# A four-layer mixer's last expert layer: chunks of 16, 12 and 4 steps become 12, 12 and 8, and the second is ranked in the tile loop

## The diff under test

The three chunks become 12, 12 and 8 steps, so 31, 31 and 23 tiles instead of 39, 31 and 15. The first chunk is routed one iteration of `layer2` earlier (5 instead of 6). The second chunk's routing, which stood in the last iteration of the recurrence (9), now stands in the tile loop, at tiles 1 to 5; the third's, which stood at tiles 4 to 8, now stands at tiles 6 to 10. The final weights move from tile 14 to tile 16.

```diff
-STEPS3 = [16, 12, 4]
-STEP03 = [0, 16, 28]
+STEPS3 = [12, 12, 8]
+STEP03 = [0, 12, 24]
...
-ROUTE_AT = {(STEP03[c] + STEPS3[c]) // BS + 2: c for c in range(CHUNKS3 - 1)}
+ROUTE_AT = {(STEP03[c] + STEPS3[c]) // BS + 2: c for c in range(1)}
+LATE_ROUTE = {1: 1, 6: 2}
...
-        ONE_BANK = 12
+        ONE_BANK = 14
...
             def logits(b):
-                if b * BS in STEP03:
-                    need(pe, idx3_done, STEP03.index(b * BS))
+                if b * BS == STEP03[1]:
+                    pe.wait_ge(idx3_done, 1)
...
             # PE, the tile loop
-                if n == 6:
-                    counted3(CHUNKS3 - 1)
+                if n - 2 in LATE_ROUTE:
+                    counted3(LATE_ROUTE[n - 2])
...
             # ACT, the tile loop
-                if n == 12:
+                if n == 14:
                     act.wait_ge(centred, 2)
...
             def pick_steps(c):
-                dve.wait_ge(logit_mm, at.stop // BS)
+                dve.wait_ge(logit_mm, NB if c else at.stop // BS)
...
             # DVE, the tile loop
-                if n == 4:
-                    pick_steps(CHUNKS3 - 1)
-                if n == 8:
-                    give_slots(CHUNKS3 - 1)
-                if n == 14:
+                if n in LATE_ROUTE:
+                    pick_steps(LATE_ROUTE[n])
+                if n - 4 in LATE_ROUTE:
+                    give_slots(LATE_ROUTE[n - 4])
+                if n == 16:
                     final_weights()
```

## What the kernel has to compute

```python
x = x + L0_ffn(L0_cond(x, ...))       # top-2 of 8 experts
x = x + L1_ffn(L1_cond(x, ...))       # a long recurrence, then a quantised gated layer
x = x + L2_ffn(L2_cond(x, ...))
x = x + L3_ffn(L3_cond(cond, x, ...)) # what the change touches
# x is 128 rows x 32 steps x 128 features

def L3_cond(h, z, W, b, alpha):       # recurrence over the 32 steps
    for t in range(32):
        gate = sigmoid(h @ Wh.T + z[:, t] @ Wz.T + b)
        h = tanh(h * (1 - alpha) + gate * z[:, t])
        hs[:, t] = h

def L3_ffn(hs, Wg, W1, W2):           # top-2 of 8 experts, with a capacity
    top_v, top_i = top_k(hs @ Wg.T, 2)
    gates = softmax(top_v)
    pos = rank of each (row, step) among those that chose the same expert
    keep = pos < cap
    inp, g = split(rows_of_expert @ W1[e]);  h = gelu(inp) * g
    y = h @ W2[e]
    return sum over the two choices of gates * keep * y
```

## Where the time went without the edit

| what | before |
|---|---|
| median of three runs (lowest to highest) | 828.65 us (828.17 to 831.1) |
| the profiled execution's own time | 827.88 us |
| its span in the profile | 826.1 us |
| PE busy | 584.3 us (71%) |
| DVE busy | 579.5 us (70%) |
| ACT busy | 459.4 us (56%) |
| POOL busy | 265.0 us (32%) |
| first transpose of the tile loop on PE | 635.08 us |
| POOL's scatters of the last layer | 590.21 to 671.2 us |
| POOL's gathers of the last layer begin | 723.17 us |

### Its profile

One profiled execution on the slowest core, in us unless ns is written; L12 is line 12 of the kernel. 1 busy time (PEld: TensorE's weight loads), 2 busy tenths in 40 slices (PEclk: granted clock), 3 DMA queues, 4 the chain that ended last, 5 costly groups with the idle time before them and its releaser, 6 DMA issues.

```text
span 826.1 us, 12385 instructions
## 1 busy us (share of the span) xinstructions
PE 584.3 (71%) x3344; PEld 476.6 (58%) x3344; DVE 579.5 (70%) x1397; ACT 459.4 (56%) x1000; POOL 265.0 (32%) x269
## 2 busy tenths in 40 slices
PE   6559999999999987669700005675664879999860
PEld 6458987779877766457500003454443668777650
DVE  6789776757666745567989895887844767677762
ACT  4646665556554434448698647786332456566540
POOL 0777752000720017100000000221377730077274
PEclk9999999999999999879955556998775989999995
DMA  9939542112321012000000004000012222245351
GB/s 337 353 106 319 166 109 59 45 31 73 102 54 44 20 55 52 17 0 1 0 0 0 0 0 152 1 1 0 19 52 89 89 81 78 77 127 159 91 137 61
DMA packets 67249, 65.21 MB, mean 79 GB/s; under 512 B 8306, under 2 KB 56946, under 8 KB 67188
## 3 DMA queue, kind: packets, MB, share of 16 engines
q1 hardware_dynamic: 58996, 47.52, 18.5%
q0 software_dynamic: 8192, 16.92, 7.2%
HBM read 31.34 MB, written 33.07 MB: 78 GB/s over the span
## 4 chain that ended last, share of the span: by engine, by line
PE 43%; DVE 20%; ACT 14%; POOL 10%; issue 9%; DMA 4%; POOLq 0%; DVEq 0%; SPq 0%; ACTq 0%
PE bank L581 4%; POOL xrows L1993 4%; PE bank L560 3%; PE bank L569 3%; ACT gate_s L1085 3%; PE bank L875 3%; POOL hrow L1972 3%; ACT gate_s L1097 3%; PE bank L561 3%; PE bank L562 3%; PE bank L515 3%; PE bank L601 2%; POOL xrows L1958 2%; PE bank L516 2%; PE bank L517 2%
## 5 line engine op out<-in xcount | busy, mean ns | idle before, releaser
L1972 POOL DMA_INDIRECT hrow<-yrows,idx x64 | 61.1, 955 | 167.2 <-DMA yrows<-ysb 148.6
L2006 POOL DMA_INDIRECT hsrow<-yrows,idx x64 | 60.8, 950 | 85.9 <-DMA yrows<-ysb 66.6
L1958 POOL DMA_INDIRECT xrows<-hrow,idx x64 | 66.1, 1034 | 40.7 <-DVE idx L1336 21.5
L581 PE MATMUL bank<-wall,hT_hi 128*128 (+1 forms) x255 | 77.7, 339 | 1.1 <-DVE wall L1301 0.6
L2012 POOL TENSOR_TENSOR wall<-wall_raw,wall 128x512 fp32r<-128x512 f32 x8 | 10.0, 1274 | 211.2 <-ACT wall L1170 211.2
L1993 POOL DMA_INDIRECT xrows<-hsrow,idx x64 | 61.8, 965 | 47.7 <-DVE idx L1336 28.5
L875 PE MATMUL bank<-wall,hT_hi 128*128 x170 | 61.1, 360 | 13.3 <-DVE hT_lo L1879 9.0
L1455 DVE SCALAR_TENSOR_TENSOR h<-bank,xg,silu 128x352 f32<-128x352 f32 x85 | 49.5, 582 | 20.6 <-ACT silu L992 11.0
L690 PE MATMUL bank<-con,tiny 128*1 128x128 f32 x5 | 1.8, 352 | 86.5 <-DVE tiny L1613 86.5
L560 PE MATMUL bank<-wall,xg_hi 128*128 x170 | 59.4, 349 | 1.8 <-DVE xg_lo L1441 1.8
L992 ACT ACTIVATE silu<-bank,xg 128x352 f32<-128x352 f32 x85 | 47.3, 556 | 22.4 <-PE bank L562 21.8
(11 more groups left out here) (332 smaller groups left out, 1954.8 us busy)
## 6 DMA issues: line engine op xcount, KB each, us to landing
yrows<-ysb SPq DMA_DIRECT2D x170, 64.0 KB
xrows<-zeros SPq DMA_DIRECT2D x11, 792.0 KB, 9.1
xg<-xrows SPq DMA_DIRECT2D x19, 264.0 KB, 3.5
xg<-xrows SPq DMA_DIRECT2D x19, 256.0 KB, 2.9
wall_raw<-in_w_up SPq DMA_DIRECT2D x8, 352.0 KB, 11.0
tok<-in_x SPq DMA_DIRECT2D x4, 512.0 KB, 9.0
wall_raw<-in_w SPq DMA_DIRECT2D x2, 1024.0 KB, 6.6
out<-orow SPq DMA_DIRECT2D x8, 256.0 KB, 2.2
```

The costliest lines, as they stand in the source:

```text
L581: last = pe.matmul(y, hT_hi[0:rows, n % 2, at], weights(n, rows, DOWN0 + 2 * P * c, 2 * P), start=(c == 0), stop=(c == 2))
L1958: nc.gpsimd.indirect_dma_start(out=xrows[c], out_offset=bass.IndirectOffsetOnAxis(ap=idx[:, k, s:s + 1], axis=0), in_=hrow[:, s, :], in_of ...
L1972: nc.gpsimd.indirect_dma_start(out=yg[:, k, s - STEP0[c], :], out_offset=None, in_=yrows[c], in_offset=bass.IndirectOffsetOnAxis(ap=idx[:, ...
L2006: nc.gpsimd.indirect_dma_start(out=yg3[q % 4][:, k, j, :], out_offset=None, in_=yrows3[c], in_offset=bass.IndirectOffsetOnAxis(ap=idx[:, k ...
```

## Measured

The kernel now needs 1.4% more time.

| what | before | after |
|---|---|---|
| median | 828.84 us (828.17 to 831.1, 4 runs) | 841.51 us (840.57 to 843.19, 4 runs) |
| ratio, with its 95% interval | | 1.0145 (1.0125 to 1.0165) |
| the profiled execution's own time | 827.88 us | 841.77 us |
| its span | 826.1 us | 840.0 us |
| PE busy | 584.3 us | 592.1 us |

The change made the kernel slower by 12.7 us. The tile loop starts earlier, and yet its last tile is kept later; the place where the time goes is near its start. Lines of the new kernel stand one higher than before (L875 is now L876).

What follows compares the result with a forecast made beforehand. It took the tile loop's start, held by the recurrence's last rows and the first chunk's scatters and loads, and POOL's gathers at the end as bounds; -7.6 + 8 + 4.1 = +4.5 us, likeliest 832.5 us, range 826.5 to 837 us.

Steps and rivals of the forecast that it cites:

- The earlier start: Before the tile loop: narrower first routing and the second chunk's routing leaving the recurrence move the first transpose earlier, 7.6 us gained.
- The routing in the loop: Among the first tiles: about 15 us of routing on DVE in four pieces, PE idle about 3 us each, 8 us lost.
- The tail: After the last tile is stored: 16 gathers of the third chunk follow it, ending at 822.0 instead of 817.9, 4.1 us lost.
- The sum: Whole kernel: -7.6 + 8 + 4.1 = +4.5 us, about 833 us, likeliest 832.5 us.
- The strongest way to no slowdown: In the tile loop: VectorE's slack takes up most added routing, only 3 us lost there, about 828 us; no separate chance given.
- The sign: Whole kernel: slower by 4.5 us; chances 0.46 slower by over 0.5%, 0.41 within 0.5%, 0.13 faster by over 0.5%.

## Review

### Why the prediction was wrong: it counted the waits for the routing, and not the slower tiles behind them

The main cause of the 12.7 us: ranking the second chunk among the first tiles of the loop. With the late ranking alone and the old chunk sizes the kernel took 841.25 us; with the new sizes alone and the ranking left in the recurrence it took 832.87 us. The changed kernel took 841.51 us, and before 828.84 us.

Point by point, with what the traces show of each term:

- **The earlier start, forecast as 7.6 us gained: right as a sum, with luck in its parts.** From a fixed point ahead of all routing, the modulation of the third layer's fifth block, to the loop's first transpose the time fell from 86.6 to 79.6 us, 7.0 us. The forecast counted two of TensorE's waits as gone, 3.77 and 2.61 us, and 1.2 us net for the recurrence. But 1.51 and 1.26 us of these waits remained, so they gave 3.6 us and not 6.4, while the recurrence up to the last logits gave 3.4 us; the two errors nearly cancelled. Each half of the change alone gives much less: 2.3 us with the sizes alone, nothing with the late ranking alone, where TensorE waited 7.69 us for the rows that 32 scatters had still to bring.
- **The routing in the loop, forecast as 8 us lost: the step that failed.** The forecast gave each of four pieces of routing about 3 us of idle TensorE, set the old waits against the new, and left the time of the tiles between them as it was. From tile 0 to tile 19 the loop took 57.1 us instead of 43.4, 13.7 us more; the rest of the loop only 0.7 us more. The waits came out near the forecast: TensorE idled 2.00, 3.76, 0.74 and 3.15 us at the four pieces, and 15.0 us instead of 8.1 in the whole stretch, 6.9 us more. What the forecast put at nothing is the other 6.8 us, TensorE's busy time, 42.2 us instead of 35.3; only about 1 us of it is added work. Behind the waits TensorE ran at a mixture of 1.2 and 2.4 GHz, with a granted clock of 0.75 in this stretch against 0.87 before, and tiles stood 2.56 us apart instead of 1.59. That it was the clock was tested: with 51 matmuls that compute nothing put into the waits the granted clock was 0.93, 5.2 of the 13.7 us came back, and the kernel took 834.04 us (what else lies between that and 841.51 us stands, in the traces, ahead of the routing, and its cause stays open). The 8.5 us that remained are close to the 8 us of the forecast.
- **The tail, forecast as 4.1 us lost: right.** From the last tile kept to the end the time went from 26.2 to 30.8 us, 4.6 us. It belongs to the sizes: the two kernels with a last chunk of 4 steps have 26.2 us, the three with 8 steps 30.7 to 30.9 us. The second chunk's gathers were over before the last tile was stored, and 16 gathers at 1.25 us followed it where POOL's row of 32 gathers had begun well before.
- **The sum.** -7.0 + 13.7 + 0.7 + 4.6 = 12.0 us by the traces, and 12.7 us by the medians; the two profiled spans differ by 13.9 us, of which 2.0 us lie ahead of the first routing, where the change does nothing. The forecast of 4.5 us lacked 5.7 us in the one term. The strongest way to no slowdown, that VectorE's slack takes up most of the added routing, did not occur: TensorE's four waits at the pieces came to 9.7 us, against 3.0 us at two pieces before.

The sign was forecast, but the range ended at 837 us, below the measured time, since its upper side had no term for the clock although the trace of the kernel before held one: it already had two tiles at 2.57 and 2.56 us after its waits.

The Trainium skill's page "TensorE: Matmul & The Clock Gate" says in its Part 1 that TensorE's clock has a half and a full rate and follows how busy the engine has lately been. The trace agrees: the granted clock was 0.75 with the waits and 0.93 with matmuls in them. The same part of the Trainium skill's page puts the penalty of the ramp below 1% of a typical kernel's span. No run here shows that penalty for the whole kernel; in this one stretch the 5.2 us are 0.6% of 841.5 us. They were also a good third of the loss there, so a small share of the span can still decide a comparison of two kernels.

### What to carry to other kernels

Moving work off one engine's recurrence into a pipelined loop is not free because that engine has idle time there on average. Before the change VectorE was busy for 28.8 of 43.4 us among the first tiles, and still the added pieces had no room: each piece of 3.4 to 4.2 us, which stood ahead of the tiles in its program, left TensorE idle for up to 3.76 us, and the waits cost TensorE part of its clock as well. When a forecast has TensorE waiting several times in close succession, add a term for the tiles behind each wait at the lower clock, from rows of the same loop that ran at it. And when a chunk at the end grows, count what must follow the last tile: here 8 more gathers at 1.25 us, 10 us, of which 4.6 us showed in the time.

### What the runs showed of the hardware

Products that compute nothing made this kernel faster: 51 matmuls of 128x128 by 512 columns in TensorE's waits took the time from 841.51 to 834.04 us, with 5.2 us of it seen between tile 0 and tile 19, where the granted clock rose from 0.75 to 0.93. The step between two products of the same tile shows the two levels in this kernel: 0.43 us behind a wait, as from 659.75 to 660.18 us after the change, and 0.23 us where the granted clock was near its full rate, as from 660.63 to 660.86 us before it.
